# A decoder layer with a routed expert stage on one core: the experts' first layer in three fp32r products, its weights split in the loop

## The chip, the cores and the metric

The kernel runs on one core of a Trainium2 chip. The metric is the device time of one execution in microseconds; before the change it is 807.99 us, the median of 3 runs (806.84 to 808.23).

## What is computed

Input are 4 sequences of 512 rows with 256 values, fp32. Two attention layers with layer norm come first and are not touched. The third part is a mixture of experts:

```
logits = xf @ gate_w + gate_b                  # xf: 2048 x 256, 8 experts
top_w, top_i = jax.lax.top_k(logits, 2)
gw = softmax(top_w)
for e in range(8):
    h = gelu(xf @ w1[e] + b1[e])               # w1[e]: 256 x 1024
    out = out + combine[:, e:e + 1] * (h @ w2[e] + b2[e])   # w2[e]: 1024 x 256
shared = gelu(xf @ ws1 + bs1) @ ws2 + bs2
x = layernorm(x + out + shared)
```

Only the two chosen experts of a row count, so the kernel gathers rows by expert and computes those alone.

## The kernel before

**The stages.** Attention takes the first 370 us. The shared expert runs in 8 chunks of 256 rows (`shared_hidden`, `shared_output`), each product as three fp32r products of a high and a low part (`mm3`, line 247: high times high, high times low, low times high). While it runs, GpSimd scatters every row twice into `slot_rows` in DRAM, sorted by expert and padded to tiles of 128 rows: 39 tiles. `table` holds the expert of each tile. SyncE loads the weights of experts 0 and 1 early (`EARLY = 2`) and those of 2 to 7 once the last chunk of the shared expert is done, two experts at a time.

**Homes of the shared expert's result.** `shared_y` lies over `ws`, the raw shared weights, with room for all 16 row blocks. For a chunk, VectorE adds the bias to the products (line 1225) and then the rows (line 1228), and SyncE sends 256 KB to `row_sum` (`rows_kept`, line 381). SyncE sends chunks 0 to 4, waits for the scatters, loads the first two tiles of rows and the table of gates (lines 388 to 392), sends chunks 5 and 6, waits for the last chunk's products, and loads the experts, with chunk 7 sent after the first of them.

**The expert loop.** It runs over the tiles; the loop body holds two, with parity q. For tile t:

- TensorE: `turn_x(t)` turns the gathered rows in two transposes (line 1792); `hidden(t)` is the first layer, 128 rows by 1024, in four fp32 matmuls of 512 columns with the turned rows standing and the weights moving (line 1809); `turn_h(t)` turns the result in eight transposes (line 1820); `output(t)` is the second layer in eight fp32 matmuls of 256 columns (line 1829). The profile shows each fp32 matmul as two records. The order is hidden(t+1), turn_x(t+2), output(t), turn_h(t+1), then the next tile.
- ScalarE: `x_out(t)` copies the turned rows to SBUF (line 806, shown as line 613) and issues the DMA of the rows of t+2 (line 809); `gelu(t)` is eight ACTIVATEs (line 815); `weight(t)` multiplies by the gate (line 824). A step is x_out(t+2), gelu(t+1), weight(t).
- VectorE: `h_out(t)` copies the hidden values out of PSUM in two copies (line 1330); `y_sum(t)` adds the expert's bias (line 1338).
- GpSimd: `rows_out(t)` adds the tile's rows to `row_sum` by an indirect DMA (line 597). It begins when all chunks of the shared expert have been sent.

The order is written out by hand in `expert_tiles` of each engine, and semaphores tie the engines together: hidden(t+1) waits for x_out and for h_out(t); turn_h(t+1) for h_out(t+1) and gelu(t); output(t) for gelu(t) and y_sum(t-1). An expert's number is read from `table` into a register where it is used (`value_load`); such reads are not rows of the profile.

Of the kernel before, what the change touches and what calls it, by code (L numbers as in the profile page):

```python
# [21 lines left out]
F = mybir.dt.float32  # L22
# [7 lines left out]
P = 128  # L30
# [24 lines left out]
EARLY = 2  # L55

# [16 lines left out]
def build(nc, x_d, xT_d, cT_d, w_d, brow_d, bcol_d, gate_w_d, gate_b_d,  # L73
          w1_d, b1T_d, w2_d, b2_d, ws1_d, bs1T_d, ws2_d, bs2_d, out_d):
    ctx = ExitStack()
    with ctx:  # L76
# [3 lines left out]
        def sem(name):  # L80
# [9 lines left out]

        XW = sb("XW", [P, B * NT, ROW])
# [76 lines left out]
        mo = ExitStack()  # L168
        ws = sb("ws", [P, EW], F, mo)
# [5 lines left out]
        xT = sb("xT", [P, 2, KD, P], F, mo)  # L175
# [4 lines left out]
        shared_y = ws[:, :].rearrange("p (t d) -> p t d", d=D)  # L180
# [17 lines left out]
        table = sb("table", [P, TILES], I32, mo)  # L198
        mo.close()
# [32 lines left out]
          xT_ps xT_out meta_in gate_set h_ps h_out hT_ps hT_out y_ps y_sum y_out y_idx  # L232
# [23 lines left out]
        def _(sp):  # L256
# [124 lines left out]
            def rows_kept(c):  # L381
                sp.wait_ge(s["sy_out"], c + 1)
                sp.dma_start(row_sum[bass.ts(c, CT), :].rearrange("(n p) d -> p n d", p=P),
                             shared_y[:, bass.ds(2 * c, 2), :]).then_inc(s["kept_out"], 16)

            for c in range(CHUNKS - 3):
                rows_kept(c)
# [29 lines left out]
        def _(pool):  # L417
# [169 lines left out]
            pool.wait_ge(s["kept_out"], 16 * CHUNKS)  # L587
# [23 lines left out]
        def _(act):  # L611
# [189 lines left out]
            def expert_tiles(table_expert):  # L801
                def x_out(t, q, reused=True):
                    if reused:
                        act.wait_ge(s["h_ps"], t - 1)
                    act.wait_ge(s["xT_ps"], t + 1)
                    copy(xT[:, q, :, :], ps[:, 7 * q, 0:KD * P].rearrange("p (k t) -> p k t", k=KD), "xT_out")
# [36 lines left out]
                for t in range(2 * LOOPS, TILES):  # L843
                    step(t, t % 2)
# [14 lines left out]
        def _(dve):  # L859
# [361 lines left out]

            def y_out(c):
                dve.wait_ge(s["sy_ps"], c + 1)
                rows = shared_y[:, 2 * c:2 * c + 2, :]
                nc.vector.tensor_tensor(rows, ps[:, Y_BANK[c], :].rearrange("p (n d) -> p n d", n=2),
                                        b2b[:, 0:1, :].broadcast_to([P, 2, D]), ALU.add).then_inc(s["sy_sum"], 1)
                dve.wait_ge(s["sy_sum"], c + 1)
                nc.vector.tensor_tensor(rows, rows, X[:, 2 * c:2 * c + 2, :], ALU.add).then_inc(s["sy_out"], 1)
# [47 lines left out]
            dve.wait_ge(s["eb_in"], 64)  # L1276
            y_out(0)
# [38 lines left out]
            x_split(4)  # L1316
            y_out(1)
            for c in range(3, CHUNKS):
                h_split(c)
                if c + 2 < CHUNKS:  # L1320
                    x_split(c + 2)
                y_out(c - 1)

            def expert_tiles(table_expert):
# [19 lines left out]
                for t in range(2):  # L1344
                    h_out(t + 1)
                    y_sum(t, t, False)
                with dve.Fori(1, 1 + LOOPS) as i:
                    for q in range(2):
                        h_out(2 * i + q + 1)
                        y_sum(2 * i + q, q, True)  # L1350
                for t in range(REST, TILES):
                    if t + 1 < TILES:
                        h_out(t + 1)
                    y_sum(t, t % 2, True)
# [28 lines left out]
        def _(pe):  # L1383
# [343 lines left out]
            def shared_output(c):  # L1727
                if c >= 2:
                    pe.wait_ge(s["sy_sum"], c - 1)
# [56 lines left out]
            def expert_tiles(w):  # L1786
                def turn_x(t, q):
                    pe.wait_ge(xs_in[q], 8 * (t - q) + 16)
                    if not (isinstance(t, int) and t < 2):
                        pe.wait_ge(s["xT_out"], t - 1)  # L1790
# [8 lines left out]
                def weights(e):  # L1799

                    pe.wait_ge(s["we_in"], (e // EARLY) * (32 * EARLY) + 32 * EARLY)
# [22 lines left out]
                def output(t, e):  # L1824
                    pe.wait_ge(s["hT_out"], t + 1)
                    if not (isinstance(t, int) and t == 0):
                        pe.wait_ge(s["y_sum"], t)
# [11 lines left out]
                e0, e1, e2 = expert(0), expert(1), expert(2)  # L1839
                weights(e2)  # L1840
                hidden(0, 0, e0)
                turn_h(0)
                hidden(1, 1, e1)
                turn_x(2, 0)
                output(0, e0)
                turn_h(1)
                hidden(2, 0, e2)
                turn_x(3, 1)
                output(1, e1)
                turn_h(2)  # L1850
                with pe.Fori(1, 1 + LOOPS) as i:
                    t = 2 * i
                    e1 = expert(t + 1)
                    weights(e1)
                    hidden(t + 1, 1, e1)
                    e0 = expert(t)
                    e2 = expert(t + 2)
                    turn_x(t + 2, 0)
                    output(t, e0)
                    weights(e2)  # L1860
                    turn_h(t + 1)
                    hidden(t + 2, 0, e2)
                    turn_x(t + 3, 1)
                    output(t + 1, e1)
                    turn_h(t + 2)
                for t in range(REST, TILES):
                    if t + 1 < TILES:
                        e1 = expert(t + 1)
                        weights(e1)
                        hidden(t + 1, (t + 1) % 2, e1)  # L1870
                    if t + 2 < TILES:
                        turn_x(t + 2, t % 2)
                    output(t, expert(t))
                    if t + 1 < TILES:
                        turn_h(t + 1)

# [40 lines left out]
```

## Time and profile before

| | us |
|---|---|
| median of 3 runs | 807.99 |
| the profiled execution | 804.95 |
| its span, first to last instruction | 803.20 |
| TensorE matmuls busy | 744.5 (93%) |
| VectorE busy | 405.4 (50%) |
| ScalarE busy | 332.2 (41%) |
| GpSimd busy | 218.8 (27%) |
| mean granted TensorE clock | 0.971 |

All times in rows are of the one profiled execution. A timeline row gives its start and its length in us, then engine, line and operation with the tiles written and read; "x12" counts the instructions merged in it, and the brackets tell the idle time of that engine before it and what ended it. Matmul records are pipelined: a record lasts longer than the time after which the next one starts, so pieces are measured from start to start. "fp32" in a matmul's shape also stands for fp32r operands. PE is the matmul row of TensorE, PEld its weight loads, DVE VectorE, ACT ScalarE, POOL GpSimd, SP SyncE.

### The profile page before, as it was taken

What the parts mean: (1) busy time and instruction counts of PE and PEld (TensorE: products, weight loads), DVE (VectorE), ACT (ScalarE), POOL (GpSimd) and SP (SyncE); (2) the same over time, 40 slices, a digit from 0 to 9 for tenths busy, and PEclk for the clock granted to TensorE, in tenths of its full rate; (3) what the DMA queues carried; (4) which work ended last, traced back from release to release, by engine and by line L of the source; (5) the groups of instructions that cost most, each with busy time, mean ns of one, the idle gap of its engine ahead of it and who ended that gap; (6) DMA issues with size and microseconds to landing.
All of it is one profiled execution on the core that took longest, in us unless ns stands there. A gap on an engine that the chain in (4) does not pass through costs nothing. (4 is left out here: it accounts for less than half of the span.)

```text
span 803.2 us, 14818 instructions
## 1 busy us (share of the span) xinstructions
PE 744.5 (93%) x4804; PEld 564.8 (70%) x4805; DVE 405.4 (50%) x807; ACT 332.2 (41%) x885; POOL 218.8 (27%) x217
## 2 busy tenths in 40 slices
PE   7689999999999999999999899999999999999960
PEld 5566766867696766669999856767676767676740
DVE  3758788787969766667875321212121212121214
ACT  1231556456636654473332124343434343434324
POOL 4763212151214103002078201212121212121223
PEclk9987999999999999999999999999999999999985
DMA  9952331405050713032133489412121212121116
GB/s 286 253 152 48 61 107 44 84 27 148 0 108 0 226 24 59 7 128 95 61 112 115 95 308 318 97 29 39 26 39 26 39 26 39 26 39 26 27 15 214
DMA packets 60489, 71.76 MB, mean 89 GB/s; under 512 B 15264, under 2 KB 49952, under 8 KB 59552
## 3 DMA queue, kind: packets, MB, share of 16 engines
q1 hardware_dynamic: 47968, 57.03, 25.8%
q0 software_dynamic: 7152, 9.34, 7.1%
q10 hardware_dynamic: 5328, 4.85, 2.3%
q8 instruction: 25, 0.41, 0.2%
q14 instruction: 16, 0.13, 0.1%
HBM read 45.57 MB, written 25.11 MB: 88 GB/s over the span
## 5 line engine op out<-in xcount | busy, mean ns | idle before, releaser
L815 ACT ACTIVATE hT<-ps,b1T 128x128 f32<-128x128 f32 x312 | 85.0, 383 | 167.4 <-PE ps L1820 167.3
L1829 PE MATMUL ps<-we,hT 128*128 x624 | 142.9, 383 | 2.5 <-ACT hT L815 2.5
L1809 PE MATMUL ps<-we,xT 128*128 x312 | 140.4, 593 | 0.3 <-issue 0.3
L1829 PEld LDWEIGHTS ps<-we,hT 128*128 128x128 f32 x624 | 116.8, 192 | 17.8 <-issue 3.2
L1330 DVE COPY hp<-ps 128x512 f32<-128x512 f32 x78 | 50.2, 686 | 146.5 <-PE ps L1809 146.5
L1103 DVE TENSOR_REDUCE mx<-ps 128x4 f32<-128x512 f32 (+1 forms) x128 | 103.5, 818 | 20.6 <-PE ps L1627 19.4
L1809 PEld LDWEIGHTS ps<-we,xT 128*128 128x128 f32 x312 | 56.2, 190 | 56.5 <-issue 56.5
L726 ACT ACTIVATE pT<-ps 128x256 f32<-128x256 f32 x128 | 49.2, 385 | 69.2 <-PE ps L1643 59.5
L1627 PE MATMUL ps<-k_stack,q_stack 96*128 96x256 f32 (+1 forms) x256 | 72.2, 367 | 4.7 <-DVE mx L1103 2.6
L592 POOL CAST yidx<-meta 128x1 int32<-128x1 f32 x39 | 7.3, 186 | 234.5 <-ACT yw L824 234.5
L597 POOL DMA_INDIRECT row_sum<-yw,yidx x39 | 60.9, 1561 | 30.8 <-issue 26.4
L1338 DVE TENSOR_TENSOR ysum<-ps,b2b 128x256 f32<-128x256 f32 x39 | 16.6, 424 | 103.3 <-PE ps L1829 103.3
L1627 PEld LDWEIGHTS ps<-k_stack,q_stack 96*128 96x128 f32 x256 | 40.1, 197 | 32.9 <-issue 19.3
L729 ACT ACTIVATE pT<-ps 128x256 f32<-128x256 f32 (+1 forms) x128 | 62.3, 487 | 0.0
L250 PE MATMUL ps<-ws_s,h_s 128*128 128x256 f32 x384 | 48.8, 288 | 0.0
L250 PE MATMUL ps<-xT_s,ws_s 128*128 128x256 f32 x384 | 48.2, 285 | 0.0
L250 PEld LDWEIGHTS ps<-ws_s,h_s 128*128 128x128 f32 x384 | 48.0, 197 | 0.0
L250 PEld LDWEIGHTS ps<-xT_s,ws_s 128*128 128x128 f32 x384 | 46.6, 191 | 0.2 <-issue 0.2
L1649 PE MATMUL ps<-q_stack,k_stack 98*128 98x256 f32 (+1 forms) x128 | 46.3, 362 | 0.0
L582 POOL DMA_INDIRECT slot_rows<-XW,slot_tab x32 | 36.8, 1150 | 30.1 <-DVE slot_tab L1313 20.9
L775 ACT ACTIVATE h_full<-ps,b1T 128x256 f32<-128x256 f32 x64 | 26.4, 474 | 39.5 <-PE ps L250 39.5
L1820 PE MATMUL ps<-ident,hp 128*128 128x128 f32 x312 | 40.5, 273 | 1.4 <-DVE hp L1330 1.4
(238 smaller groups left out, 1086.1 us busy)
## 6 DMA issues: line engine op xcount, KB each, us to landing
we<-in_w SPq DMA_DIRECT2D x16, 1024.0 KB, 8.9
k_stack<-k_rows SPq DMA_DIRECT2D x24, 256.0 KB, 4.9
slot_rows<-attn SPq DMA_DIRECT2D x1, 4992.0 KB, 22.0
xs<-slot_rows ACTq DMA_DIRECT2D x37, 128.0 KB, 2.1
k_rows<-k_s SPq DMA_DIRECT2D x16, 256.0 KB, 2.1
q_stack<-q_rows SPq DMA_DIRECT2D x48, 64.0 KB, 5.5
x_raw<-in_xT SPq DMA_DIRECT2D x4, 512.0 KB, 5.0
XW<-in_x SPq DMA_DIRECT2D x4, 512.0 KB, 9.2
```

Source lines behind the costliest of these rows:

```text
L250: m = nc.tensor.matmul(out, lhs(a), rhs(b), start=first and n == 0, stop=last and n == 2, skip_group_check=check)
L597: pool.indirect_dma_start(out=row_sum, out_offset=bass.IndirectOffsetOnAxis(ap=yidx[:, q, :], axis=0), in_=yw[:, q, :], in_offset=None, co ...
L726: nc.scalar.activation(pT[:, m % 2, u % 2, 0:2 * P], ps[:, bank, 256:512], ACT.Exp, scale=SCALE2)\
L729: nc.scalar.activation(pT[:, m % 2, u % 2, 2 * P:2 * P + w], ps[:, bank + 1, 0:w], ACT.Exp, scale=SCALE2).then_inc(s["b_exp"], 1)
L815: last = nc.scalar.activation(hT[:, c, :], ps[:, 4 + c // 4, (c % 4) * P:(c % 4 + 1) * P], ACT.Gelu, bias=b1T[:, bass.ds(e * NH + c, 1)])
L1103: nc.vector.tensor_reduce(mx[:, i, 2 * p:2 * p + 2, r0:r0 + nb], ps[:, 2 * ((u + flip) % 2):2 * ((u + flip) % 2) + 2, 0:nb * P].rearrange( ...
L1330: last = nc.vector.tensor_copy(hp[:, c * 512:(c + 1) * 512], ps[:, 2 + c, :])
L1627: m = nc.tensor.matmul(ps[:, 2 * ((u + flip) % 2) + j, 0:nb * P], q_stack[0:96, ha * HALF + PAIRS * j + p, n * P:(n + 1) * P], k_stack[0:9 ...
L1649: nc.tensor.matmul(ps[:, bank + 1, 0:w].rearrange("p (h n q) -> p h n q", h=2, q=P), k_stack[0:98, p, i * P:(i + 1) * P], qv[0:98, :, :].r ...
L1809: m = nc.tensor.matmul(ps[:, 2 + c, :], xT[:, q, k, :], w[:, bass.ds(e, 1), k * HID + c * 512:k * HID + (c + 1) * 512].rearrange("p o n -> ...
L1820: m = nc.tensor.transpose(ps[:, 4 + c // 4, (c % 4) * P:(c % 4 + 1) * P], hp[:, c * P:(c + 1) * P], ident[:, :])
L1829: m = nc.tensor.matmul(ps[:, 6, 0:D], hT[:, c, :], w[:, bass.ds(e, 1), KD * HID + c * D:KD * HID + (c + 1) * D].rearrange("p o n -> p (o n)"),
```

## The change

`hidden(t)` becomes twelve fp32r matmuls of 512 columns. The turned rows are kept in two parts: `xT` gets a high part by ScalarE's copy in x_out, and a low part by VectorE (`x_lo`). The expert's first-layer weights get a high part by ScalarE (`high`, two copies of 128x1024 to fp32r) and a low part by VectorE (`low`, two subtractions) into one of two homes by the tile's parity, anew for each tile, three tiles ahead in the order of the engines. `home_odd` lies over `XW`, the rows that the scatters read, and `home_even` over `ws`. So `shared_y` moves to a home of its own with room for two chunks; `y_in` adds rows and bias ahead of the products, `y_out` adds the products. Chunk 7 is sent from GpSimd's queue. TensorE reads the expert's number only for `output`.

```diff
+        home_odd = sb("home_odd", [P, 2, KD * HID], FR, over)
+        over.close()
         XW = sb("XW", [P, B * NT, ROW])
...
+        home_even = sb("home_even", [P, 2, KD * HID], FR, over)
+        over.close()
         ws = sb("ws", [P, EW], F, mo)
...
+        xT = sb("xT", [P, 2, 2, KD, P], FR, mo)
+        shared_y = sb("shared_y", [P, 2 * KEPT, D], F, mo)
...
-            for c in range(CHUNKS - 3):
+            for c in range(CHUNKS - 2):
                 rows_kept(c)
             for q in range(4):
                 sp.wait_ge(st_sent[q], 16 * 2 * T // P // 4)
...
-            rows_kept(CHUNKS - 3)
             rows_kept(CHUNKS - 2)
...
-                if e == EARLY:
-                    rows_kept(CHUNKS - 1)
...
-            pool.wait_ge(s["kept_out"], 16 * CHUNKS)
+            pool.wait_ge(s["sy_out"], CHUNKS)
+            pool.dma_start(row_sum[(CHUNKS - 1) * CT:CHUNKS * CT, :].rearrange("(n p) d -> p n d", p=P),
+                           shared_y[:, 2 * ((CHUNKS - 1) % KEPT):2 * ((CHUNKS - 1) % KEPT) + 2, :]).then_inc(s["last_kept"], 16)
+            pool.wait_ge(s["kept_out"], 16 * (CHUNKS - 1))
+            pool.wait_ge(s["last_kept"], 16)
...
+                def high(t, q):
+
+                    e = table_expert(t) - 1
+                    if isinstance(t, int) and t < 2:
+                        if t:
+                            for st in st_sent:
+                                act.wait_ge(st, 16 * 2 * T // P // 4)
+                            act.wait_ge(s["sy_sum"], CHUNKS)
+                        else:
+                            act.wait_ge(s["ws_split"], 4)
+                    else:
+                        act.wait_ge(s["h_ps"], t - 1)
+                    act.wait_ge(s["we_in"], (e // EARLY) * (32 * EARLY) + 32 * EARLY)
+                    for k in range(KD):
+                        cols = slice(k * HID, (k + 1) * HID)
+                        copy((home_even, home_odd)[q][:, 0, cols],
+                             we[:, bass.ds(e, 1), cols].rearrange("p o n -> p (o n)"), "w_hi")
...
                         x_out(t + 2, q)
+                    if not isinstance(t, int) or t + 3 < TILES:
+                        high(t + 3, 1 - q)
                     if not isinstance(t, int) or t + 1 < TILES:
                         gelu(t + 1, 1 - q)
                     weight(t, q)
 
+                high(0, 0)
+                high(1, 1)
                 x_out(0, 0, False)
                 x_out(1, 1, False)
+                high(2, 0)
                 gelu(0, 0)
...
+            def y_in(c):
+                if c:
+                    dve.wait_ge(s["kept_out"], 16 * min(c, CHUNKS - 2))
+                nc.vector.tensor_tensor(kept_rows(c), X[:, 2 * c:2 * c + 2, :], b2b[:, 0:1, :].broadcast_to([P, 2, D]), ALU.add)\
+                    .then_inc(s["sy_sum"], 1)
...
             for c in range(3, CHUNKS):
+                if c == CHUNKS - 1:
+                    y_in(c - 1)
+                    y_in(c)
                 h_split(c)
                 if c + 2 < CHUNKS:
                     x_split(c + 2)
+                if c < CHUNKS - 1:
+                    y_in(c - 1)
                 y_out(c - 1)
...
+                def x_lo(t, q):
+                    dve.wait_ge(s["xT_out"], t + 1)
+                    lo_of(xT[:, q, 1, :, :], ps[:, 7 * q, 0:KD * P].rearrange("p (k t) -> p k t", k=KD),
+                          xT[:, q, 0, :, :], "xT_lo")
+
+                def low(t, q):
+                    e = table_expert(t) - 1
+                    home = (home_even, home_odd)[q]
+                    for k in range(KD):
+                        cols = slice(k * HID, (k + 1) * HID)
+                        dve.wait_ge(s["w_hi"], 2 * t + k + 1)
+                        lo_of(home[:, 1, cols], we[:, bass.ds(e, 1), cols].rearrange("p o n -> p (o n)"),
+                              home[:, 0, cols], "w_lo")
...
+                low(0, 0)
+                x_lo(0, 0)
+                x_lo(1, 1)
+                low(1, 1)
                 y_out(CHUNKS - 1)
                 h_out(0)
+                low(2, 0)
...
                     for q in range(2):
-                        h_out(2 * i + q + 1)
-                        y_sum(2 * i + q, q, True)
+                        t = 2 * i + q
+                        h_out(t + 1)
+                        x_lo(t + 2, q)
+                        low(t + 3, 1 - q)
+                        y_sum(t, q, True)
...
-                def hidden(t, q, e):
-                    pe.wait_ge(s["xT_out"], t + 1)
+                def hidden(t, q):
+                    pe.wait_ge(s["xT_lo"], t + 1)
+                    pe.wait_ge(s["w_lo"], 2 * t + 2)
                     if not (isinstance(t, int) and t == 0):
                         pe.wait_ge(s["h_out"], t)
+                    home = (home_even, home_odd)[q]
                     for c in range(2):
                         for k in range(KD):
-                            m = nc.tensor.matmul(
-                                ps[:, 2 + c, :], xT[:, q, k, :],
-                                w[:, bass.ds(e, 1), k * HID + c * 512:k * HID + (c + 1) * 512].rearrange("p o n -> p (o n)"),
-                                start=k == 0, stop=k == KD - 1)
+                            m = mm3(pe, ps[:, 2 + c, :], lambda l: xT[:, q, l, k, :],
+                                    lambda l: home[:, l, k * HID + c * 512:k * HID + (c + 1) * 512], k == 0, k == KD - 1)
...
-                def output(t, e):
+                def output(t):
+                    e = expert(t)
                     pe.wait_ge(s["hT_out"], t + 1)
...
                 with pe.Fori(1, 1 + LOOPS) as i:
...
+                    for q in range(2):
+                        t = 2 * i + q
+                        hidden(t + 1, 1 - q)
+                        turn_x(t + 2, q)
+                        output(t)
+                        turn_h(t + 1)
```

## Rows read from the trace of the kernel before

**Rows 1.** Busy us and count of each engine by stretch, TensorE's granted clock, DMA share, GB/s
```profile
core 0: us, PE busy (x) PEld busy (x) DVE busy (x) ACT busy (x) POOL busy (x), PEclk, DMA share, GB/s
...
480.00:640.00 160.00, 160.00 (x684) 111.52 (x683) 34.56 (x61) 59.24 (x200) 35.20 (x41) 1.00 0.34 80
640.00:766.00 126.00, 126.00 (x537) 87.67 (x536) 26.12 (x46) 46.93 (x159) 26.82 (x32) 1.00 0.20 31
```

**Rows 2.** Timeline of the expert loop, one tile from hidden to hidden
```profile
611.09 3.60 PE L1809 MATMUL ps<-we,xT 128*128 x8
611.41 2.18 ACT L815 ACTIVATE hT<-ps,b1T 128x128 f32<-128x128 f32 x8 [4.00 <-PE ps L1820]
...
614.53 0.38 PE L1792 MATMUL ps<-ident,xs 128*128 128x128 f32 x2
...
614.75 3.62 PE L1829 MATMUL ps<-we,hT 128*128 x16
...
614.95 0.38 ACT L613 ACTIVATE xT<-ps 128x256 f32<-128x256 f32 x1 [0.96 <-PE ps L1792]
...
615.10 0.35 ACTq L809 DMA_DIRECT2D xs<-slot_rows  x1
...
618.20 1.04 PE L1820 MATMUL ps<-ident,hp 128*128 128x128 f32 x8
...
619.08 3.60 PE L1809 MATMUL ps<-we,xT 128*128 x8
```

**Rows 3.** Who waited for whom, 480 to 780 us: total, times, longest
```profile
ACT hT L815 <- PE ps L1820: 150.1, 37, 5.2
...
PE ps L1829 <- ACT hT L815: 2.5, 1, 2.5
```

**Rows 4.** Timeline of TensorE at fp32r products of 512 columns
```profile
142.60 3.03 PE L250 MATMUL ps<-a_s,w_s 128*128 128x512 f32 x12
145.47 0.60 PE L1412 MATMUL ps<-ident,aug 128*32 128x128 f32 x4
...
185.41 1.63 PE L250 MATMUL ps<-c_s,w_s 128*128 128x512 f32 x6
186.88 0.60 PE L1412 MATMUL ps<-ident,aug 128*32 128x128 f32 x4
```

**Rows 5.** A ScalarE copy out of SBUF: line 613's min/median/max in ns
```profile
L613 ACT ACTIVATE a_s<-x_raw x1: 1057/1057/1057, 7.4 to 7.4; 128x1024 fp32r<-128x1024 f32 x1
```

**Rows 6.** Groups and timeline: VectorE's subtraction and add, a table reload
```profile
L861 DVE TENSOR_TENSOR h_s<-h_full,h_s 128x1024 fp32r<-128x1024 f32 x16 | 20.3, 1270 | 0.6
...
L1338 DVE TENSOR_TENSOR ysum<-ps,b2b 128x256 f32<-128x256 f32 x39 | 16.6, 424 | 103.3 <-PE ps L1829 103.3
...
377.50 1.94 DVE L861 TENSOR_TENSOR h_s<-h_full,h_s 128x1024 fp32r<-128x1024 f32 x1
...
406.23 1.28 ACT L775 ACT_TABLE_LOAD   x1 [6.20 <-DVE h_s L861]
```

**Rows 7.** Timeline of the last tile's GELU and second layer
```profile
770.85 2.18 ACT L815 ACTIVATE hT<-ps,b1T 128x128 f32<-128x128 f32 x8 [5.18 <-PE ps L1820]
...
773.18 5.40 PE L1829 MATMUL ps<-we,hT 128*128 x16 [2.48 <-ACT hT L815]
```

**Rows 8.** Timeline from the shared expert's last chunks to the first tile; landing of line 383's DMAs
```profile
441.62 0.68 DVE L1225 TENSOR_TENSOR ws<-ps,b2b 128x512 f32<-128x512 f32 x1
...
449.40 0.69 DVE L1218 CAST h_s<-h_full 128x1024 fp32r<-128x1024 f32 x1 [6.37 <-PE ps L250]
...
450.78 0.82 SPq L391 DMA_DIRECT2D xs<-slot_rows  x2
...
453.02 1.08 PE L1792 MATMUL ps<-ident,xs 128*128 128x128 f32 x4 [2.28 <-DMA xs<-slot_rows]
...
461.38 3.69 PE L1809 MATMUL ps<-we,xT 128*128 x8 [0.34 <-issue]
...
DMA to landing us min/median/max: 2.2/3.2/7.8
```

More of the change, by code:

```diff
@@ L55 @@
 EARLY = 2
+KEPT = 2
 WARM = 24
@@ L88, in build @@
         row_sum = nc.dram_tensor("row_sum", (T + P, D), F, kind="Internal").ap()
+        over = ExitStack()
+        home_odd = sb("home_odd", [P, 2, KD * HID], FR, over)
+        over.close()
         XW = sb("XW", [P, B * NT, ROW])
@@ L174, in build @@
         meta = sb("meta", [P, TILES, 2], F, mo)
-        xT = sb("xT", [P, 2, KD, P], F, mo)
+        sb("xT_was", [P, 2, KD, P], F, mo)
         hp = sb("hp", [P, HID], F, mo)
@@ L231, in build @@
           ws_split sxT_ps sx_split sh_ps sh_out sh_split sh_used sy_ps sy_sum sy_out kept_out
-          xT_ps xT_out meta_in gate_set h_ps h_out hT_ps hT_out y_ps y_sum y_out y_idx
+          last_kept w_hi w_lo xT_ps xT_out xT_lo meta_in gate_set h_ps h_out hT_ps hT_out y_ps y_sum y_out y_idx
           f_step f_var f_pow f_bias f_out o_sent
@@ L383, in rows_kept @@
                 sp.dma_start(row_sum[bass.ts(c, CT), :].rearrange("(n p) d -> p n d", p=P),
-                             shared_y[:, bass.ds(2 * c, 2), :]).then_inc(s["kept_out"], 16)
-            for c in range(CHUNKS - 3):
+                             shared_y[:, 2 * (c % KEPT):2 * (c % KEPT) + 2, :]).then_inc(s["kept_out"], 16)
+            for c in range(CHUNKS - 2):
                 rows_kept(c)
@@ L805, in x_out @@
                     act.wait_ge(s["xT_ps"], t + 1)
-                    copy(xT[:, q, :, :], ps[:, 7 * q, 0:KD * P].rearrange("p (k t) -> p k t", k=KD), "xT_out")
+                    copy(xT[:, q, 0, :, :], ps[:, 7 * q, 0:KD * P].rearrange("p (k t) -> p k t", k=KD), "xT_out")
                     if not isinstance(t, int) or t + 2 < TILES:
@@ L1220, in h_split, with kept_rows @@
                     lo_of(h_s[:, 1, h, :], h_full[:, h, :], h_s[:, 0, h, :], "sh_split")
+            def kept_rows(c):
+                return shared_y[:, 2 * (c % KEPT):2 * (c % KEPT) + 2, :]
+            def y_in(c):
[3 more added lines that the diff above has]
+                    .then_inc(s["sy_sum"], 1)
             def y_out(c):
                 dve.wait_ge(s["sy_ps"], c + 1)
-                rows = shared_y[:, 2 * c:2 * c + 2, :]
-                nc.vector.tensor_tensor(rows, ps[:, Y_BANK[c], :].rearrange("p (n d) -> p n d", n=2),
-                                        b2b[:, 0:1, :].broadcast_to([P, 2, D]), ALU.add).then_inc(s["sy_sum"], 1)
                 dve.wait_ge(s["sy_sum"], c + 1)
-                nc.vector.tensor_tensor(rows, rows, X[:, 2 * c:2 * c + 2, :], ALU.add).then_inc(s["sy_out"], 1)
+                nc.vector.tensor_tensor(kept_rows(c), ps[:, Y_BANK[c], :].rearrange("p (n d) -> p n d", n=2),
+                                        kept_rows(c), ALU.add).then_inc(s["sy_out"], 1)
             def shared_weights(i, dst):
@@ L1276, in _ @@
             dve.wait_ge(s["eb_in"], 64)
+            y_in(0)
             y_out(0)
@@ L1316, in _ @@
             x_split(4)
+            y_in(1)
             y_out(1)
             for c in range(3, CHUNKS):
+                if c == CHUNKS - 1:
+                    y_in(c - 1)
+                    y_in(c)
                 h_split(c)
@@ L1340, in y_sum @@
                         .then_inc(s["y_sum"], 1)
+                low(0, 0)
+                x_lo(0, 0)
+                x_lo(1, 1)
+                low(1, 1)
                 y_out(CHUNKS - 1)
                 h_out(0)
+                low(2, 0)
                 for t in range(2):
                     h_out(t + 1)
+                    x_lo(t + 2, t)
+                    low(t + 3, 1 - t)
                     y_sum(t, t, False)
@@ L1353, in expert_tiles @@
                         h_out(t + 1)
+                    if t + 2 < TILES:
+                        x_lo(t + 2, t % 2)
+                    if t + 3 < TILES:
+                        low(t + 3, 1 - t % 2)
                     y_sum(t, t % 2, True)
@@ L1728, in shared_output @@
                 if c >= 2:
-                    pe.wait_ge(s["sy_sum"], c - 1)
+                    pe.wait_ge(s["sy_out"], c - 1)
                 for n in range(2):
@@ L1789, in turn_x @@
                     if not (isinstance(t, int) and t < 2):
-                        pe.wait_ge(s["xT_out"], t - 1)
+                        pe.wait_ge(s["xT_lo"], t - 1)
                     for k in range(KD):
@@ L1797, in expert @@
                     return pe.value_load(table[0:1, bass.ds(t, 1)], min_val=0, max_val=E - 1)
-                def weights(e):
-                    pe.wait_ge(s["we_in"], (e // EARLY) * (32 * EARLY) + 32 * EARLY)
-                def hidden(t, q, e):
-                    pe.wait_ge(s["xT_out"], t + 1)
+                def hidden(t, q):
+                    pe.wait_ge(s["xT_lo"], t + 1)
+                    pe.wait_ge(s["w_lo"], 2 * t + 2)
                     if not (isinstance(t, int) and t == 0):
                         pe.wait_ge(s["h_out"], t)
+                    home = (home_even, home_odd)[q]
                     for c in range(2):
                         for k in range(KD):
-                            m = nc.tensor.matmul(
-                                ps[:, 2 + c, :], xT[:, q, k, :],
-                                w[:, bass.ds(e, 1), k * HID + c * 512:k * HID + (c + 1) * 512].rearrange("p o n -> p (o n)"),
-                                start=k == 0, stop=k == KD - 1)
+                            m = mm3(pe, ps[:, 2 + c, :], lambda l: xT[:, q, l, k, :],
+                                    lambda l: home[:, l, k * HID + c * 512:k * HID + (c + 1) * 512], k == 0, k == KD - 1)
                     m.then_inc(s["h_ps"], 1)
@@ L1822, in turn_h @@
                     m.then_inc(s["hT_ps"], 1)
-                def output(t, e):
+                def output(t):
+                    e = expert(t)
                     pe.wait_ge(s["hT_out"], t + 1)
-                    if not (isinstance(t, int) and t == 0):
+                    if isinstance(t, int) and t == 0:
+                        pe.wait_ge(s["sy_out"], CHUNKS)
+                    else:
                         pe.wait_ge(s["y_sum"], t)
@@ L1838, in expert_tiles @@
                 pe.wait_ge(s["table_ready"], 1)
-                e0, e1, e2 = expert(0), expert(1), expert(2)
-                weights(e2)
-                hidden(0, 0, e0)
+                hidden(0, 0)
                 turn_h(0)
[L1843 to L1850, printed above, removed]
-                with pe.Fori(1, 1 + LOOPS) as i:
[L1852 to L1865, printed above, removed]
+                for t in range(2):
+                    hidden(t + 1, 1 - t)
+                    turn_x(t + 2, t)
+                    output(t)
+                    turn_h(t + 1)
+                with pe.Fori(1, 1 + LOOPS) as i:
+                    for q in range(2):
+                        t = 2 * i + q
+                        hidden(t + 1, 1 - q)
+                        turn_x(t + 2, q)
+                        output(t)
+                        turn_h(t + 1)
                 for t in range(REST, TILES):
                     if t + 1 < TILES:
-                        e1 = expert(t + 1)
-                        weights(e1)
-                        hidden(t + 1, (t + 1) % 2, e1)
+                        hidden(t + 1, (t + 1) % 2)
                     if t + 2 < TILES:
                         turn_x(t + 2, t % 2)
-                    output(t, expert(t))
+                    output(t)
                     if t + 1 < TILES:
```

1 line of the change is left out of this document (removed).

## The prediction

> **What bounds the kernel now.** I read the busy time by stretch first, then the instructions of the expert loop in order of time, then the waits. From 480 to 766 us the matmul row is busy for all of 286 us at a granted clock of 1.00, while ScalarE is busy 106 us and VectorE 61 [rows 1]. The reader is to see one engine with no gap, and two with more than half of the time free. One tile repeats every 7.99 us, from one hidden at 611.09 to the next at 619.08 [rows 2]. Read from start to start, it is: first layer 3.44 us (to 614.53), turning the next rows 0.22, second layer 3.45 (614.75 to 618.20), turning the hidden values 0.88. GELU on ScalarE waits 150.1 us in all for TensorE's turned hidden values, while TensorE waits for GELU once, 2.5 us at the very end [rows 3]. So what a change in the loop is worth is read from TensorE alone, as long as nobody else becomes late.
>
> **The products.** Removed: per tile, four fp32 matmuls of 512 columns (eight records), 3.44 us by starts [rows 2]. Added: twelve fp32r matmuls of 512 columns (two column halves, two k, three products). The nearest rows are fp32r products with a 512-column moving operand from the same helper: a run of twelve lasts from 142.60 to the next line's start at 145.47, 2.87 us or 0.239 each, and a run of six from 185.41 to 186.88, 1.47 us or 0.245 each [rows 4]. A run pays something once for its first product; six more products cost 2.87 − 1.47 = 1.40, 0.233 each. I take 12 × 0.233 = 2.80 us per tile, as what stands ahead of hidden in the loop are transposes that follow without a gap; the ends are 2.59 and 2.87. Saved: 3.44 − 2.80 = 0.64 us per tile, on TensorE's own path, for all 39 tiles: **25.0 us**, with 22.2 and 33.2 as ends.
>
> The low end of that price comes from the second layer: its sixteen records of fp32 run 216 ns apart (3.45 / 16) [rows 2]. The Trainium skill, "TensorE: Matmul & The Clock Gate", section "Back-to-back issue gap", states N/2.4 + 2.5 ns at the full clock, which is 216 ns for 512 columns; by it the first layer would be 2.59 us and the gain 33 us. The rows of fp32r at 512 columns say 233 to 245 at the full clock, and a measured row of the very form goes ahead of the rule.
>
> **ScalarE's new work.** Per tile two copies of 128x1024 from fp32 to fp32r, out of SBUF. The one such copy in the trace took 1057 ns [rows 5]. So 2.1 us per tile, 82 us in all, on an engine that is idle for over half the loop. What matters is the place: ahead of GELU(t+1). Count from the start of hidden(t+1) as 0. turn_x starts at 2.80. The copy of the turned rows starts 0.42 after it (614.53 to 614.95), at 3.22; the work before it, GELU(t) and the gate's product, ends 2.90 after its hidden (614.95 less 0.96 idle is 613.99) [rows 2]. Then come 0.38 of copy, the DMA issue of 0.35 [rows 2], and the look-up of the expert's number, which has no row: three look-ups on TensorE stand in the 0.34 us of idle time ahead of 461.38 [rows 8], and I allow 0.34 for one. High starts by 4.3 and ends by 6.4. The tile ends at 2.80 + 0.22 + 3.45 + 0.88 = 7.35, and GELU starts 0.32 later (611.09 to 611.41) [rows 2], at 7.67. Slack 1.2 us, so cost nothing: output(t) covers it. With that cover gone it would be 2.1 us per tile.
>
> **GELU's own cover** becomes thinner. It ends 0.32 + 2.18 = 2.50 after hidden starts [rows 2], and TensorE needs 0.15 to take it up (773.03 to 773.18) [rows 7], so output(t) may start at 2.65. It wants to start at 2.80 + 0.22 = 3.02, where it was 3.66. Slack 0.37 us, and 0.16 with products at 216 ns. The look-up of the expert on TensorE, moved to just ahead of output, has 12 products and two transposes in front of it, and those that the loop makes now leave no gap in its rows [rows 2]: nothing, or at most 0.34 per tile (13 us) if it is not hidden.
>
> **VectorE's new work.** The low part of the turned rows, 128x256 from PSUM: the nearest row, of that shape, is 424 ns; and two subtractions of 128x1024 at 1.27 us [rows 6]. Together 2.96 us per tile. In order: h_out(t+1) from 3.1 to 4.4, x_lo to 4.85, low's first half to 6.7 (behind high's first, which ends at 5.4), its second to 8.0, y_sum to 8.4. One such subtraction took 1.94 [rows 6]; with two like it, 9.7. y_sum(t) is needed for output(t+1) at 7.35 + 3.02 = 10.4, and h_out(t+2) is due then too. Slack 0.7 to 2 us: nothing. The low weights are needed a tile or more later. Behind the waits of low on VectorE stands only y_sum(t), and behind it ScalarE's gate product, which comes after GELU(t+1) anyway, and then GpSimd's scatter.
>
> **The transition.** A chunk's result is now made by one operation ahead of the products (rows plus bias) and one behind them, two instructions of 128x512 as before (0.68 each) [rows 8]. y_in waits for the DMA that sends the chunk before away. This is close at chunk 6: chunk 5 is finished near 443 (two operations from 441.62), its DMA lands 3.2 us later at the median, so y_in(6) and y_in(7) run until about 448, and h_split(7) is not wanted before 449.40 [rows 8]. Nothing, or up to 3 us if the landing takes the 7.8 of the slowest. On ScalarE high(1,1) waits for the scatters, which SyncE passes at 450.78, and ends near 453.0; the first turned rows come at 453.02 and are wanted by hidden(0) at 461.38 [rows 8]. Nothing. low(0,0), two x_lo and low(1,1) are 6 us on VectorE from about 454, and end ahead of y_out(7), whose products end near 461. The moved DMAs: SyncE sends chunk 5 before it waits for the scatters, some 7 us earlier than now; the last chunk goes by GpSimd's queue, behind the scatters, where nothing waits but rows_out(0), and that needs the first tile's result. Both cost nothing, and SyncE's queue of expert loads is one issue shorter. The look-ups ahead of hidden(0) go: I take 0.1 of the 0.34 us. The 2.28 us in which TensorE waits for the first rows stay, and so does the tail.
>
> **Sum.** 804.95 (the profiled execution's own time; its span is 803.20) − 25.0 − 0.1 = 779.9. The median of the runs, 807.99, is 3.04 above the profiled execution: 782.9, given as **783.0 us**.
>
> **Rivals.** (a) fp32r goes at 216 ns: 33 us, 775 us. For it, the second layer's pace, which is also that of the page named above; against it, the runs in rows 4. Chance 0.07. (b) Something of the new order shows by 0.1 to 0.35 us per tile (the look-up ahead of output, GELU's thinner cover, a dearer first product), or some us at the transition: gain 10 to 21 us, 787 to 798 us. For it, a slack of only 0.37 and a look-up that no row prices alone; against it, a loop that shows no gap with as many look-ups now. Chance 0.18. (c) Slower: ScalarE becomes the bound at high, ahead of GELU, because its table is reloaded for the copies and again for GELU. From one GELU to the next ScalarE then needs 2.18 for GELU, 0.40 for the rest of the gate's product, 1.07 to the first copy, 0.15 to get on, two copies of 1.06 and what is added: 5.9 us plus the addition. The period passes today's 7.99 when the addition is more than 2.1 us per tile. Two reloads at 1.28 [rows 6] are 2.56: a period of 8.48, 39 × 0.49 more, 827 us. Against it, no reload stands in the loop now, where the copies of the turned rows and GELU alternate [rows 2]; copies at twice their row would do the same. Chance 0.05. (d) The waits of (b) give back the whole gain, 808 us: 0.03.
>
> **Numbers.** The forecast's own case has 0.67, and 778 to 786 us. A measurement of this kernel can tell about 0.2%, 1.6 us, from no change. Faster has that case, (a) and (b), 0.92; same 0.02; slower 0.06, of which 0.05 is (c). The range holds the forecast's case and the nearer part of (b), and comes close to (a): 776 to 790.
>
> **What would show it.** In the profile after: hidden's products 0.23 to 0.24 us apart, a period of 7.3 to 7.4 us, the matmul row still full in the loop at clock 1.00, the copies near 1.06 us each and done about a microsecond before GELU's input, no wait of TensorE for hidden values or low weights. The prediction is wrong if a gap stands ahead of output or hidden in each tile, if the period is not the sum of the four pieces, if the copies take 2 us, or if the clock falls in the loop.

## The result, and the profile after

The changed kernel takes 775.60 us in the median of 10 runs, the kernel before 806.98 beside it: a ratio of 0.961 (95% interval 0.958 to 0.964), some 31 us. The forecast was 783.0 with a range of 776 to 790. The direction and the place were right, the size too small: the time lies just below the range. A second comparison on another occasion gave 775.99 against 804.12, ratio 0.964 (0.960 to 0.968), 28 us. The two profiled executions, 804.95 and 777.74 us, differ by 27.2. The twelve products gave what was forecast. What the forecast had too high was the step from the profiled execution to the median, and what it had too low was the gain ahead of the first tile.

Busy us of each engine in the loop of the kernel after, by stretch:

```profile
core 0: us, PE busy (x) PEld busy (x) DVE busy (x) ACT busy (x) POOL busy (x), PEclk, DMA share, GB/s
480.00:640.00 160.00, 160.00 (x831) 137.40 (x830) 93.58 (x131) 108.82 (x263) 38.63 (x44) 1.00 0.35 82
640.00:735.00 95.00, 95.00 (x495) 81.60 (x494) 55.05 (x78) 62.54 (x154) 22.80 (x26) 1.00 0.21 33
```

Beside [rows 1]: TensorE still has no gap at the full clock, ScalarE went from 37% to 67% busy, VectorE from 21% to 58%. One tile in order of time:

```profile
596.37 3.02 PE L257 MATMUL ps<-home_odd,xT 128*128 128x512 f32 x12
596.77 2.18 ACT L841 ACTIVATE hT<-ps,b1T 128x128 f32<-128x128 f32 x8 [0.95 <-PE ps L1889]
...
599.23 0.38 PE L1865 MATMUL ps<-ident,xs 128*128 128x128 f32 x2
...
599.45 3.62 PE L1901 MATMUL ps<-we,hT 128*128 x16
...
599.52 1.29 DVE L1375 COPY hp<-ps 128x512 f32<-128x512 f32 x2 [1.80 <-PE ps L257]
...
601.11 2.01 ACT L621 ACTIVATE home_odd<-we 128x1024 fp32r x2 [1.08 <-issue]
602.31 2.36 DVE L892 TENSOR_TENSOR home_odd<-we,home_odd 128x1024 fp32r<-128x1024 f32 x2 [1.18 <-ACT home_odd L621]
...
602.90 1.04 PE L1889 MATMUL ps<-ident,hp 128*128 128x128 f32 x8
...
603.70 2.57 PE L257 MATMUL ps<-home_even,xT 128*128 128x512 f32 x10
604.10 2.18 ACT L841 ACTIVATE hT<-ps,b1T 128x128 f32<-128x128 f32 x8 [0.98 <-PE ps L1889]
```

Read it beside [rows 2]. The period is 7.33 us (596.37 to 603.70), where it was 7.99. First layer 2.86, turning the rows 0.22, second layer 3.45, turning the hidden values 0.80: that last piece lost 0.08, as the record of the first product after the transposes starts that much earlier. ScalarE ends the two copies at 603.12 and then idles 0.98 for TensorE. The waits of the loop:

```profile
DVE hp L1375 <- PE ps L257: 66.3, 36, 3.1
ACT hT L841 <- PE ps L1889: 37.9, 35, 4.0
```

No TensorE row waits for the new work, and VectorE and ScalarE still wait for TensorE. The window of these two lines is 480 to 740 us; in the same window of the kernel before ScalarE's wait for the turned hidden values was 133.0 us:

```profile
ACT hT L815 <- PE ps L1820: 133.0, 33, 4.1
```

It is 37.9 now. VectorE also waits 41.0 us in all for ScalarE's high parts (21.2 and 19.8 for the two homes), which costs TensorE nothing.

Where do the 27.5 us between the two spans (803.2 and 775.7) come from? First products of tiles 0, 1 and 38 mark the stretches. After:

```profile
459.35 2.96 PE L257 MATMUL ps<-home_even,xT 128*128 128x512 f32 x12
...
464.54 3.00 PE L257 MATMUL ps<-home_odd,xT 128*128 128x512 f32 x12
...
735.49 3.05 PE L257 MATMUL ps<-home_even,xT 128*128 128x512 f32 x12
...
745.35 5.40 PE L1901 MATMUL ps<-we,hT 128*128 x16 [2.48 <-ACT hT L841]
```

and before, where tile 0 begins at 461.38 [rows 8]:

```profile
467.39 3.60 PE L1809 MATMUL ps<-we,xT 128*128 x8
...
762.78 3.60 PE L1809 MATMUL ps<-we,xT 128*128 x8
```

Tiles 1 to 38 took 295.39 and take 270.95: 24.4 us for 37 periods, 0.66 each. Tile 0 gives 0.8 (6.01 to 5.19). The tail is equal within 0.2. And tile 0 begins 2.0 us earlier, where the prediction had put 0.1.

### The profile page after: what moved, and what is told of

The parts are those of the page before. It is cut to its first block and busy times, and to the rows that moved or that the text cites. A ratio compares the mean times of both kernels' runs of the same rounds, so it can differ in the third digit from the quotient of the medians.

```text
span 775.7 us, 15678 instructions
## 1 busy us (share of the span) xinstructions
PE 718.5 (93%) x4960; PEld 592.3 (76%) x4961; DVE 507.6 (65%) x924; ACT 410.4 (53%) x963; POOL 218.6 (28%) x218
## 5 line engine op out<-in xcount | busy, mean ns | idle before, releaser
L892 DVE TENSOR_TENSOR home_even<-we,home_even 128x1024 fp32r<-128x1024 f32 x40 | 47.2, 1221 | 22.4 <-ACT home_even L621 22.3
L257 PE MATMUL ps<-home_even,xT 128*128 128x512 f32 x240 | 60.7, 401 | 0.0
L892 DVE TENSOR_TENSOR home_odd<-we,home_odd 128x1024 fp32r<-128x1024 f32 x38 | 44.8, 1221 | 20.9 <-ACT home_odd L621 20.9
L257 PE MATMUL ps<-home_odd,xT 128*128 128x512 f32 x228 | 57.0, 399 | 0.0
L621 ACT ACTIVATE home_even<-we 128x1024 fp32r x40 | 40.1, 1049 | 26.3 <-issue 16.9
L257 PEld LDWEIGHTS ps<-home_even,xT 128*128 128x128 f32 x240 | 43.5, 188 | 9.1
L621 ACT ACTIVATE home_odd<-we 128x1024 fp32r x38 | 38.1, 1049 | 20.3 <-issue 17.0
L257 PEld LDWEIGHTS ps<-home_odd,xT 128*128 128x128 f32 x228 | 41.4, 188 | 8.0
```

The source lines that it names most:

```text
L257: m = nc.tensor.matmul(out, lhs(a), rhs(b), start=first and n == 0, stop=last and n == 2, skip_group_check=check)
L621: nc.scalar.activation(out, in_, ACT.Copy).then_inc(s[name], 1)
L892: nc.vector.tensor_tensor(out, full, hi.bitcast(F), ALU.subtract).then_inc(s[name], 1)
```

## The experiments

**Both kernels again**, unchanged, in one job.

> The kernel before, again, for a second profile. The loop (first layer of tile 1 to first layer of tile 38) was 295.4 us and is deterministic by every theory, within 0.2 us. Theory A (the measured gain over the loop's 25 us is the low clock ahead of the first tile, 1.4 us, and chance before 100 us): the profile shows the last shared chunk's products again near 7.3 us at a clock under 1.00 after an idle stretch of 2.3 us. Theory B (that low clock was one execution's chance): 5.9 to 6.0 us here, and the ratio to itself is 1.00 within 0.3%.

> The changed kernel, again. Both theories: the loop (tile 1 to tile 38) 271.0 us within 0.2, ratio between 0.959 and 0.966. Theory A: the last shared chunk's products take 6.0 us at full clock again. Theory B: they may take 7.3 us here, and differences between executions come from the stretch up to 100 us, where the clock was low for 10 us in one profile and 14 in the other.

Measured 806.38 (ratio 1.0005, 0.997 to 1.004) and 775.99 us (0.964). The row of the last shared chunk before the loop:

```profile
454.32 0.41 PE L1792 MATMUL ps<-ident,xs 128*128 128x128 f32 x2 [2.34 <-DMA xs<-slot_rows]
...
455.31 6.00 PE L250 MATMUL ps<-ws_s,h_s 128*128 128x256 f32 x48
461.56 1.98 PE L1809 MATMUL ps<-we,xT 128*128 x4 [0.24 <-issue]
```

TensorE waits 2.34 us for the first rows as in [rows 8], but the 48 products behind take 6.00 us here, at the full clock; in the first profile of the kernel before they took 7.31 (453.74 to 461.05). So that low clock (0.80 over 453.70 to 461.10) was one execution's, as theory B said. Executions differ by such stretches. The same rows in the second profile of the changed kernel:

```profile
452.81 0.41 PE L1865 MATMUL ps<-ident,xs 128*128 128x128 f32 x2 [0.88 <-DMA xs<-slot_rows]
...
459.56 2.96 PE L257 MATMUL ps<-home_even,xT 128*128 128x512 f32 x12
```

It has the last second layer in 3.71 us at a granted clock of 1.00, where the first has 5.40 at 0.68:

```profile
745.56 3.71 PE L1901 MATMUL ps<-we,hT 128*128 x16 [2.48 <-ACT hT L841]
```

That is most of why the second pair of spans differs by 29.8 us (803.7, 773.9) and the first by 27.5.

**The moved homes alone.** The kernel before with `KEPT = 2`, `y_in`, `y_out` and the moved DMAs; the loop untouched.

> The kernel before with only the moved homes: shared_y in two places, rows plus bias ahead of the products, chunk 5 sent ahead of the scatters' wait, chunk 7 from GpSimd's queue. The loop is untouched, 7.98 us a tile. Theory A: part of the 31 us lies here: 1 to 5 us faster than before (ratio 0.994 to 0.999), with less idle time of TensorE ahead of the first rows. Theory B: within 1.6 us of before, ratio 0.998 to 1.002.

803.08 us, ratio 0.997 (0.994 to 1.000). The group of the 32 scatters on GpSimd, the kernel before and this one:

```profile
L582 POOL DMA_INDIRECT slot_rows<-XW,slot_tab x32 | 36.8, 1150 | 30.1 <-DVE slot_tab L1313 20.9 <-issue 7.2 <-DMA slot_rows<-XW,slot_tab 1.8
```

```profile
L581 POOL DMA_INDIRECT slot_rows<-XW,slot_tab x32 | 35.4, 1107 | 30.1 <-DVE slot_tab L1325 21.0 <-issue 7.2 <-DMA slot_rows<-XW,slot_tab 2.0
```

They are busy 1.4 us less. From the first scatter to the first transposes of gathered rows it is 50.5 us in both profiles of before (402.55 to 453.02 in the first) and 48.7 to 49.0 in this one and in both of the changed kernel. TensorE waits for those rows in all of them, so the chain from the router over the scatters to the first rows sets when tile 0 can begin, and the change shortened it. The time alone, 1.0 us under the kernel before, fits either theory; the rows speak for theory A, though not by the low clock that I had counted to it.

**Only VectorE's order.** The kernel before with the two additions turned round, homes and DMAs as they were. The rows plus bias are also made at the places that they have in the changed kernel, and TensorE waits for the later of the two additions:

```diff
+            def y_in(c):
+                nc.vector.tensor_tensor(shared_y[:, 2 * c:2 * c + 2, :], X[:, 2 * c:2 * c + 2, :],
+                                        b2b[:, 0:1, :].broadcast_to([P, 2, D]), ALU.add).then_inc(s["sy_sum"], 1)
             def y_out(c):
...
                 nc.vector.tensor_tensor(rows, ps[:, Y_BANK[c], :].rearrange("p (n d) -> p n d", n=2),
-                                        b2b[:, 0:1, :].broadcast_to([P, 2, D]), ALU.add).then_inc(s["sy_sum"], 1)
+                                        rows, ALU.add).then_inc(s["sy_out"], 1)
```

> The kernel before, with only VectorE's two additions of the shared expert's result turned round: rows plus bias ahead, products plus that behind. Homes, DMAs and the loop as before. In two traces of before the 32 scatters on GpSimd are busy 36.8 us, in all with the moved homes 35.4, and the first rows for the loop come 1.4 to 1.8 us earlier after the first scatter. If VectorE's order is the cause, 35.4 here too, and the time is 1 to 2 us under before (ratio 0.997 to 0.999). If the place and time of the DMAs of the chunks is the cause, 36.8 and no change.

```profile
L582 POOL DMA_INDIRECT slot_rows<-XW,slot_tab x32 | 35.5, 1108 | 30.1 <-DVE slot_tab L1317 21.0 <-issue 8.1 <-DMA slot_rows<-XW,slot_tab 0.9
```

35.5 us: VectorE's order makes the scatters shorter, not the DMAs' places. From the first scatter to the first transposes it is 48.9 us here. The time, 802.91 us, ratio 0.998 (0.996 to 1.000), is on the expected side but not clear of no change.

The single scatters show where the 1.4 us lie. Most take 0.96 us, and those beside VectorE's work up to 1.67. In the kernel before, three that begin 0.45 us after line 1228's addition take 1.08 each; with the order turned round they take 0.96. The larger part, 1.0 us, is in one place, where two scatters meet VectorE's split of a chunk's hidden values:

```profile
425.48 1.27 POOL L582 DMA_INDIRECT slot_rows<-XW,slot_tab  x1 [0.30 <-issue]
425.94 0.69 DVE L1218 CAST h_s<-h_full 128x1024 fp32r<-128x1024 f32 x1 [5.48 <-PE ps L250]
...
427.06 1.67 POOL L582 DMA_INDIRECT slot_rows<-XW,slot_tab  x1 [0.30 <-DMA slot_rows<-XW,slot_tab]
```

In y_order the two that meet the same split take 0.96 and 1.01 us (427.67, 428.94), as they begin at other moments of it. So the order matters largely by where scatters and VectorE's instructions fall against each other; what makes a scatter wait there was not tested.

**The products back.** The changed kernel with all its splits and waits, but:

```diff
-                    home = (home_even, home_odd)[q]
+                    e = expert(t)
                     for c in range(2):
                         for k in range(KD):
-                            m = mm3(pe, ps[:, 2 + c, :], lambda l: xT[:, q, l, k, :],
-                                    lambda l: home[:, l, k * HID + c * 512:k * HID + (c + 1) * 512], k == 0, k == KD - 1)
+                            m = nc.tensor.matmul(
+                                ps[:, 2 + c, :], xT[:, q, 0, k, :].bitcast(F),
+                                w[:, bass.ds(e, 1), k * HID + c * 512:k * HID + (c + 1) * 512].rearrange("p o n -> p (o n)"),
+                                start=k == 0, stop=k == KD - 1)
```

> The changed kernel with the four fp32 products in the first layer again, reading the expert's weights and the high part of the turned rows; all copies, subtractions and waits stay. Leaves out the low part of the turned rows. If the gain is TensorE's products alone, the loop's period returns to 7.98 us and the time lies 25 to 26 us over the changed kernel, 0 to 6 under the kernel before (what the moved homes and orders bring). If the splits cost something that the shorter products hid, it is slower than the kernel before.

803.69 us, ratio 0.998 (0.995 to 1.001), 27.7 over the changed kernel, where 25 to 26 was expected. The period is back:

```profile
601.31 3.60 PE L1880 MATMUL ps<-we,xT 128*128 x8
...
609.30 3.60 PE L1880 MATMUL ps<-we,xT 128*128 x8
```

7.99 us, with every copy and subtraction in place. From tile 1 to tile 38 it is 295.4 us again (465.54 to 760.98). The splits cost the loop nothing, and the loop's gain is the products' alone; what the medians differ by beyond it has to lie outside the loop.

**More copies on ScalarE.** n copies more per tile, n = 1 and 3, ahead of the two of `high`, to a place that nobody reads:

```diff
+                    for n in range(3):
+                        act.wait_ge(s["sx_split"], 2 * CHUNKS + 3 * t + n)
+                        copy(spare, b2b[:, 0:2, :].rearrange("p o n -> p (o n)"), "sx_split")
                     for k in range(KD):
```

> The changed kernel with one more ScalarE copy of 128x512 in each high (source: the experts' bias, to a place that is not read): about 0.65 us more of ScalarE per tile ahead of GELU. The trace of the changed kernel shows ScalarE idle 0.95 to 0.98 us before GELU. If that is the slack, no change: within 2 us of the changed kernel. If ScalarE were on the path already (the rival of the prediction), 39 x 0.65 = 25 us slower.

> The same with three such copies: 1.9 to 2.1 us more of ScalarE per tile. The slack ahead of GELU is 0.95 us and output's wait allows about 0.4 more, so 0.55 to 0.75 us per tile shows: 21 to 30 us slower than the changed kernel, near the kernel before (797 to 806 us), with TensorE waiting for GELU. If copies cost in full, 75 us slower; if ScalarE has more room than thought, less than 10.

One copy: 775.80 us, no change. Three: 791.73, 15.9 over that, where 21 to 30 was expected: 0.41 us per tile for 1.95 us of copies:

```profile
601.88 1.95 ACT L621 ACTIVATE xT_was<-b2b 128x512 f32<-128x512 f32 x3 [0.73 <-issue]
603.74 1.99 ACT L621 ACTIVATE home_even<-we 128x1024 fp32r x2
...
605.63 2.15 ACT L844 ACTIVATE hT<-ps,b1T 128x128 f32<-128x128 f32 x8
```

GELU now starts 0.88 us after hidden (604.75) and not 0.40, with no idle time before it. So ScalarE's room is about 1.5 us per tile (1.95 less 0.41), half a microsecond more than its idle time shows and more than I expected. The rest is likely output's cover of 0.3, and work around the copies that moved together (0.73 of issue where there was 1.08).

**Eight products.** Leaves out the product of the rows' low part with the weights' high part.

```diff
-                            m = mm3(pe, ps[:, 2 + c, :], lambda l: xT[:, q, l, k, :],
-                                    lambda l: home[:, l, k * HID + c * 512:k * HID + (c + 1) * 512], k == 0, k == KD - 1)
+                            for n, (x, y) in enumerate(PARTS[0:2]):
+                                m = nc.tensor.matmul(ps[:, 2 + c, :], xT[:, q, x, k, :],
+                                                     home[:, y, k * HID + c * 512:k * HID + (c + 1) * 512],
+                                                     start=k == 0 and n == 0, stop=k == KD - 1 and n == 1)
```

> The changed kernel without the product of the rows' low part with the weights' high part: eight products of 512 columns in the first layer where there were twelve; all else, the low part of the rows too, stays. If only TensorE's products counted, the tile would be 4 x 0.233 = 0.93 us shorter, 36 us in all (740 us). By the reckoning of the prediction GELU's cover is thin: output may start 2.65 us after hidden does, and wants to start at 3.02 with twelve products. So the tile gains 0.37 us at most (less what the trace shows: 2.5 + 0.15 against 2.86 + 0.22), 14 to 17 us in all, 759 to 762 us, with TensorE waiting for GELU in each tile. If the cover were as thick as before (a rival: GELU is far from the path), 740 us.

764.46 us: 11.5 less, 0.3 us per tile, where TensorE was spared 0.93. That is less than the 14 to 17 expected. The rest went to a wait that did not exist before:

```profile
605.61 0.38 PE L1865 MATMUL ps<-ident,xs 128*128 128x128 f32 x2
...
606.43 1.77 PE L1903 MATMUL ps<-we,hT 128*128 x7 [0.44 <-ACT hT L841]
```

Output starts 2.74 us after hidden (603.69), so 2.74 is what GELU needs, where I had reckoned 2.65. The wait costs more than the 0.44 of its row: from turn_x to output it is 0.82 us where it was 0.22, and output itself takes 3.55 (599.35 to 602.90) where it took 3.45. The changed kernel's output starts 3.08 after hidden. So its slack is 0.34 us.

**Eight products, GELU earlier.** The same, with the semaphore raised after four of the eight transposes and again after eight:

```diff
-                    m.then_inc(s["hT_ps"], 1)
+                        if c % 4 == 3:
+                            m.then_inc(s["hT_ps"], 1)
...
-                    act.wait_ge(s["hT_ps"], t + 1)
                     for c in range(NH):
+                        if c % 4 == 0:
+                            act.wait_ge(s["hT_ps"], 2 * t + 1 + c // 4)
```

> The eight-product kernel (without the rows' low part times the weights' high part) with GELU of the first four blocks released after four of the eight transposes. There TensorE waited 0.44 us per tile for GELU, by the theory because GELU's 2.2 us no longer fit under hidden and turn_x. GELU can now begin 0.44 us earlier, so the wait goes: 12 to 17 us less than eight products (748 to 752 us). If the wait has another cause (the look-up of the expert ahead of output, 0.3 to 0.5 us), no change: 763 to 765 us.

749.41 us, ratio 0.932 (0.928 to 0.936), 15 less than eight products and 27 less than the changed kernel, as expected.

```profile
602.26 2.17 ACT L842 ACTIVATE hT<-ps,b1T 128x128 f32<-128x128 f32 x8 [0.79 <-PE ps L1892]
602.29 2.11 PE L1882 MATMUL ps<-home_even,xT 128*128 128x512 f32 x8
604.24 0.38 PE L1866 MATMUL ps<-ident,xs 128*128 128x128 f32 x2
...
604.59 3.72 PE L1905 MATMUL ps<-we,hT 128*128 x16
...
608.93 2.09 PE L1882 MATMUL ps<-home_odd,xT 128*128 128x512 f32 x8
```

GELU starts as hidden does, the period is 6.64, and the theory of the cover holds: the wait was GELU's, not the look-up's. Output still starts 0.35 us after turn_x and not 0.22, so a little is left. It is the fastest kernel here, with one of the three products left out. The early release in the changed kernel itself, where no wait stood, was not run.

**The tail kept busy.** Nine matmuls that nobody reads, while TensorE waits for the last GELU:

```diff
+                    if t + 1 == TILES:
+                        for _ in range(9):
+                            nc.tensor.matmul(ps[:, 2, :], home_even[:, 0, 0:P], home_even[:, 0, 0:512],
+                                             start=True, stop=True)
                     output(t)
```

> The changed kernel with nine matmuls of 512 columns that nobody reads, ahead of the last tile's second layer, in the 2.5 us in which TensorE waits for GELU. In three of four traces of the kernels so far the clock was low behind that wait and the last second layer took 5.4 us instead of 3.5. If executions differ by that, this one shows 3.5 us always, and is 1 to 2 us faster than the changed kernel in the median (ratio to before lower by 0.001 to 0.003). If it is the earlier stretches that differ, no change.

777.09 us, ratio 0.966 (0.962 to 0.970): no gain in the median. The rows:

```profile
743.67 2.34 PE L1932 MATMUL ps<-home_even 128*128 128x512 f32 x9
746.39 3.71 PE L1901 MATMUL ps<-we,hT 128*128 x16 [0.38 <-ACT hT L841]
```

The last second layer takes 3.71 us at a granted clock of 1.00, but so it did without help in one of the changed kernel's two profiles, in eight_products and in copies_1, whose tail is the changed kernel's, while copies_3, products_back and homes_only show 5.40. So it is not shown that the nine matmuls did it. Executions also differ by as much early on: 60 to 75 us shows a granted clock of 0.66 in both profiles of before and in the second of the changed kernel, and 0.55 and 0.54 in its first and in this one.

## Why the prediction fell short

- **What bounds the loop**: right. TensorE has no gap before or after, and with the products back the period is 7.99 again.
- **The price of twelve products**, 2.80 us per tile and 0.64 saved: close, in part by two errors that offset each other. Hidden took 2.86, 0.06 more than priced, but turning the hidden values takes 0.08 less. So the period fell by 0.66, 25.3 us for the 39 tiles against 25.0. The rule of the Trainium skill weighed there ("TensorE: Matmul & The Clock Gate", "Back-to-back issue gap", 216 ns for 512 columns, which the page gives for single matmuls) is not what this form does: 2.86 / 12 is 0.238 us each at the full clock. Rival (a) is out, though its time came nearest: 775 for the wrong reason.
- **ScalarE**: right in kind. The copies take 1.0 us each, priced at 1.06. They are done 0.98 before GELU's input, not 1.2, since the look-up and issue ahead of them take 1.08 where I allowed 0.69. Rival (c) is out: the loop shows no table reload, and even two microseconds more of copies give back only 16 us.
- **GELU's cover**: right. Slack 0.34 against 0.37 (GELU needs 2.74 and not 2.65, and output is due at 3.08 and not 3.02); it decides what any further cut of the first layer brings.
- **VectorE**: right. low ends 8.3 us after hidden starts, and 8.0 was reckoned.
- **The transition, 0.1 us: wrong, and this is the step of the mechanism that failed.** It measured 2.0 us: tile 0 begins that much earlier in either pair of profiles (461.38 to 459.35, 461.56 to 459.56). The first pair alone would mislead, as it holds 1.3 us of low clock in the kernel before and a later start of the scatters in the changed one; the second has neither. I wrote that "the 2.28 us in which TensorE waits for the first rows stay". They were the end of a chain of scatters on GpSimd, and with the reordered additions on VectorE the scatters are busy 1.4 us less (homes_only and y_order both show it). In the second pair, where the first scatter begins at the same time (403.79, 403.82), the first rows are turned 1.5 us earlier. I had followed the new waits of VectorE and ScalarE through this stretch and taken GpSimd's 32 scatters as fixed. The look-ups that left TensorE's way brought the rest: from the start of the last chunk's products to tile 0 it is 6.25 us in the second profile of before (455.31 to 461.56) and 5.84 in the changed kernel (453.51 to 459.35), so 0.4 and not 0.1. It is 5.83 with the products back (453.80 to 459.63), so the form of the products is not the cause, and 6.29 and 6.24 in homes_only and y_order, which keep the look-ups.
- **From the profiled execution to the median, 3.04 us added: wrong too, and the largest part of the miss in the number.** The changed kernel's profiled execution, 777.74, lies 2.1 us above its median and not 3.0 below it, so this term was off by 5.2 of the 7.4 us between 783.0 and 775.6. The transition is 1.9 and the loop 0.3. 807.99 was the median of 3 runs. With seven more it is 806.98, and later medians of the same kernel are 806.38, 804.12, 804.58 and 804.29. The slower executions have a lower mean granted clock: among the 29 beside 804.12, the fastest took 801.38 at 0.975 and the slowest 811.92 at 0.963. So a profile's distance to a median of three is no constant to carry over. The first comparison's 31 us lies at the high end of what the later ones bear out; how much of its last 3 us is chance I can't say.

## What to carry to other kernels

Where one engine is full in a loop, a cheaper form on it is worth its difference times the tiles, and work moved to the others is free up to the cover of the wait that ends next: work out that cover, as it also says how far the next cut will carry. Where such a cover has run out, release the consumer after half of the producer's instructions; here that brought 15 us, once a product was left out and TensorE had begun to wait. At a transition, follow the chain that is awaited back to its engine and ask what runs beside it: a change of order on another engine can shorten or lengthen it though no wait between the two is touched. How much depends on where their instructions happen to meet, so it has to be measured. And a median of few runs moves by as much as such terms do, so measure the starting point with enough of them.

## What the runs showed of the hardware

An fp32r product of 512 columns takes 0.238 us in the loop (2.86 / 12) and an fp32 product of the same shape 0.86 (3.44 / 4), both at the full clock, so three fp32r products cost 83% of one in fp32. The same 32 scatters with the same data take 36.8 or 35.4 us of GpSimd by the order and place of VectorE additions of 0.7 us; a single one takes 0.96 to 1.67. The last second layer, behind 2.5 us in which TensorE waits, takes 3.71 us at a granted clock of 1.00 or 5.40 at 0.68, in two executions of the same kernel.
